# Two scaling passes of the last quantisation move to GpSimd, and the gate weights' block maxima move later

## The diff under test

GpSimd gets two products behind its work on the weights: `over = hid * inverse` for columns 0 to 384, and `hq = grid * scale` for columns 0 to 640. VectorE waits for the first ahead of the clamp and leaves out both. In layer 0, `largest(0, 0)` no longer stands inside the last group's product but behind it, and `largest(0, 1)`, which stood there, goes into step 0 of layer 1's attention.

```diff
+POOL_PARTS = 1
@@ gpsimd
+            first = slice(0, GU_AT[1])
+            pool.wait_ge(G["hid"], 1)
+            pool.wait_ge(G["inverse"], 1)
+            pool.tensor_tensor(blocks(over[:, first]), blocks(hid[:, first]),
+                               spread(blk[:, 5, 0:GU_AT[1] // BLK], GU_AT[1]), ALU.mult).then_inc(G["overfirst"], 1)
+            for part in range(POOL_PARTS):
+                cols = slice(DOWN_AT[part], DOWN_AT[part + 1])
+                pool.wait_ge(G["ongrid"], part + 1)
+                pool.tensor_tensor(blocks(hq[:, cols]), blocks(grid[:, cols]),
+                                   spread(blk[:, 2, cols.start // BLK:cols.stop // BLK], cols.stop - cols.start),
+                                   ALU.mult).then_inc(G["hq%d" % part], 1)
@@ vector, take_weighed, between the divisors' copy and the product
                 if L is L0 and g == L0.groups - 1:
-                    meanwhile0()
                     dve.wait_ge(s["pv"], g + 1)
@@ vector, behind layer 0's attention
-            def meanwhile0():
-
-                largest(0, 0)
             attention0()
-
-            largest(0, 1)
+            largest(0, 0)
@@ vector, between1(t)
+                if t == 0:
+                    largest(0, 1)
                 if t == 1:
                     largest(2, 1)
@@ vector, the end
-            inverse0 = scale_inverse(first)
+            dve.reciprocal(part(5, first), part(4, first)).then_inc(G["inverse"], 1)
             done(e4m3_1)
             least1 = scale_least(second, unscaled)
-            done(inverse0)
-            over_scale(first)
             done(least1)
             inverse1 = scale_inverse(second)
             done(inverse1)
             dve.sem_inc(G["hscale"], 1)
             done(over_scale(between))
+            dve.wait_ge(G["overfirst"], 1)
             clamp(over[:, 0:DOWN_AT[1]]).then_inc(G["clamped"], 1)
...
                 then(add_grid(over[:, cols], power[:, cols]))
+                if half < POOL_PARTS:
+                    off_grid(over[:, cols], power[:, cols], grid[:, cols]).then_inc(G["ongrid"], 1)
+                    continue
                 then(off_grid(over[:, cols], power[:, cols], grid[:, cols]))
```

More of the change, by code:

```diff
@@ L259, in build @@
             "wblkmax", "gmax", "wscale", "wover", "wsquare", "wgrid", "wfp4",
-            "y1", "wturned", "centred", "xq", "turn_xq", "xqT", "gu", "silu", "hid", "hscale", "clamped", "square", "hq0", "hq1", "turn_h", "hT0", "hT1", "down",
+            "y1", "wturned", "centred", "xq", "turn_xq", "xqT", "gu", "silu", "hid", "hscale", "inverse", "overfirst", "ongrid", "clamped", "square", "hq0", "hq1", "turn_h", "hT0", "hT1", "down",
             "final", "out")}
```

## What the kernel has to compute

```python
x = x + tanh(g_xattn[0]) * L0_xattn(layernorm(x), ctx, ctx, mask)      # 16 heads of 16
x = x + tanh(g_ffn[0])   * L0_ffn(layernorm(x))                        # ternary weights, int8 activations
x = x + tanh(g_xattn[1]) * L1_xattn(layernorm(x), ctx, ctx, fside)     # 16 heads of 64
x = x + tanh(g_ffn[1])   * L1_ffn(layernorm(x))                        # nvfp4 on weights and activations

def fake_quant_nvfp4(x, global_scale):          # blocks of 16
    amax = max(abs(xb), axis=-1)
    sc8 = e4m3(clip(amax / 6 * global_scale, 0, 448))
    dq = sc8 / global_scale
    a = clip(abs(xb) / dq, 0, 6)                # the kernel: "over", hid times an inverse per block
    return sign(xb) * FP4[a] * dq               # the kernel: "hq", grid times a scale per block

hidden = silu(nvfp4_linear(x, gate_w)) * nvfp4_linear(x, up_w)     # 128 x 1024 on each core
return nvfp4_linear(hidden, down_w)             # w: global_scale = 448 * 6 / max(abs(w))
```

## Where the time went without the edit

| | |
|---|---|
| time, median of 3 runs | 187.86 us (186.98 to 205.41) |
| the profiled execution's own time | 186.12 us |
| its span, slowest of 8 cores | 184.3 us |
| busy: PE, DVE, ACT, POOL | 95%, 77%, 65%, 32% |
| chain that ended last: PE, DVE, ACT, DMA | 73%, 14%, 4%, 4% |
| TensorE, last group's product of layer 0 | 57.56 to 59.91 us |
| TensorE, turn of columns 0 to 640 at the end | from 178.57 us |
| ScalarE, copy of these columns | 179.06 to 179.76 us |
| TensorE, turn of columns 640 to 1024 | from 180.38 us |
| VectorE, last residual | 181.70 to 182.18 us |

### Its profile

One profiled execution on the slowest core, in us unless ns is written; L12 is line 12 of the kernel. 1 busy time (PEld: TensorE's weight loads), 2 busy tenths in 40 slices (PEclk: granted clock), 3 DMA queues, 4 the chain that ended last, 5 costly groups with the idle time before them and its releaser, 6 DMA issues.

```text
span 184.3 us, 4315 instructions; the slowest of 8 cores (183.1 to 184.3 us)
## 1 busy us (share of the span) xinstructions
PE 174.5 (95%) x1699; PEld 146.4 (79%) x1700; DVE 141.8 (77%) x322; ACT 119.9 (65%) x210; POOL 58.3 (32%) x69
## 2 busy tenths in 40 slices
PE   7999799999999999999999999999999999987793
PEld 7747788777767889888897888978889898785682
DVE  2346998898898897884849999585938998795992
ACT  4358699998875146379467596675955797396440
POOL 8069000017806910000000745528143384300000
DMA  6846899999089500000000000000004100000001
GB/s 95 215 165 142 201 221 234 252 322 317 29 244 261 185 0 0 4 0 0 2 4 0 0 4 2 0 4 2 0 4 153 75 5 0 0 4 0 4 0 32
DMA packets 4452, 14.65 MB, mean 79 GB/s; under 512 B 848, under 2 KB 1360, under 8 KB 3536
## 3 DMA queue, kind: packets, MB, share of 16 engines
q1 hardware_dynamic: 4288, 14.30, 29.0%
q10 hardware_dynamic: 144, 0.07, 0.1%
HBM read 11.09 MB, written 0.13 MB: 61 GB/s over the span
## 4 chain that ended last, share of the span: by engine, by line
PE 73%; DVE 14%; ACT 4%; DMA 4%; issue 3%; SPq 1%; DVEq 0%
PE ps_t L569 12%; PE ps_o L681 11%; PE ps_j L552 8%; PE ps_s L630 7%; DMA t_ctxT<-ctxT_dram 4%; PE ps_s L563 4%; PE ps_s L612 3%; PE ps_t L563 3%; PE ps_s L552 3%; PE ps_j L563 2%; DVE t_probs L1171 2%; PE ps_s L737 2%; PE ps_t L838 2%; PE ps_s L863 2%; PE ps_o L552 2%
## 5 line engine op out<-in xcount | busy, mean ns | idle before, releaser
L921 ACT ACTIVATE t_probs<-t_probs,t_negmax 128x1024 f32<-128x1024 f32 x32 | 36.8, 1151 | 13.0 <-DVE t_negmax L1171 12.7
L933 ACT ACTIVATE t_pt<-ps_t 128x512 f32<-128x512 f32 x49 | 27.3, 596 | 5.2 <-PE ps_t L569 5.0
L569 PE MATMUL ps_t<-t_ident,t_probs 128*128 128x128 f32 x224 | 30.0, 274 | 0.4 <-DVE t_pt L1191 0.4
L569 PEld LDWEIGHTS ps_t<-t_ident,t_probs 128*128 128x128 f32 x224 | 25.6, 140 | 4.6 <-issue 1.0
L466 POOL TENSOR_SCALAR t_rec_wide<-t_rec 128x128 f32<-128x128 f32 x12 | 5.1, 426 | 59.5 <-DVE t_rec L1178 28.4
L681 PE MATMUL ps_o<-t_pt,t_v 128*64 128x128 f32 (+1 forms) x416 | 21.7, 277 | 0.3 <-issue 0.2
L1171 DVE CUSTOM_DVE_ANT_0 t_probs<-ps_s,t_mask_bias 128x1024 f32<-128x1024 f32 x16 | 19.4, 1220 | 2.5 <-PE ps_s L612 2.3
L1171 DVE CUSTOM_DVE_ANT_0 t_probs<-ps_s,t_fside 128x1024 f32<-128x1024 f32 x16 | 19.4, 1217 | 1.9 <-PE ps_s L630 1.8
L681 PEld LDWEIGHTS ps_o<-t_pt,t_v 128*64 128x64 f32 (+1 forms) x416 | 16.8, 124 | 4.9 <-issue 3.4
L493 POOL TENSOR_TENSOR t_w_fp<-t_w_fp,t_wblk 128x512 bf16<-128x512 bf16 x12 | 12.7, 1060 | 24.1 <-DVE t_w_fp L1423 24.1
L749 PE MATMUL ps_t<-t_clock 128*128 128x128 bf16 x258 | 17.3, 233 | 2.8 <-POOL t_clock L416 1.0
(11 more groups left out here) (273 smaller groups left out, 435.4 us busy)
## 6 DMA issues: line engine op xcount, KB each, us to landing
t_w_raw<-w_ff_dram SPq DMA_DIRECT2D x3, 1024.0 KB, 10.9
t_k<-t_k_hi SPq DMA_DIRECT2D x16, 128.0 KB, 3.0
t_ctxT<-ctxT_dram SPq DMA_DIRECT2D x2, 512.0 KB, 7.6
t_k<-t_k_lo SPq DMA_DIRECT2D x8, 128.0 KB, 3.5
t_wk<-wk_dram SPq DMA_DIRECT2D x1, 1024.0 KB, 9.2
t_wq<-wq_dram SPq DMA_DIRECT2D x1, 1024.0 KB, 8.7
t_wv<-wv_dram SPq DMA_DIRECT2D x1, 1024.0 KB, 11.9
t_wp<-wp_dram SPq DMA_DIRECT2D x1, 1024.0 KB, 5.8
```

The lines of the kernel that those rows point to most:

```text
L569: mm = pe.transpose(bank[:, i * P:(i + 1) * P], piece, eye)
L921: act.activation(probs[:, t % NB, :], probs[:, t % NB, :], ACT.Exp, scale=-1.0, bias=negmax[:, n, t:t + 1], accum_out=den[:, n, t:t + 1]). ...
L933: act.activation(pt[:, g % 2, t % L.side, chunks, :].rearrange("p c q -> p (c q)"), turn_bank(L, t, half)[0], ACT.Copy).then_inc(s["copyac ...
```

## Expected

TensorE was taken to fill most of the span, with short VectorE, ScalarE and TensorE chains deciding at the changed places. At the end 0.45 us gained and 0.6 lost made about 0.15 us slower; predicted 187.6 us, 186.6 to 188.7.

## On the chip

Change in run time: +0.6%.

| | before | after |
|---|---|---|
| time, median of 21 runs | 188.24 us | 189.45 us |
| ratio after / before, 95% interval | | 1.006 (1.0037 to 1.0083) |
| span of the profiled execution, slowest core | 184.3 us | 186.9 us |
| spans of the eight cores | 183.1 to 184.3 us | 183.8 to 186.9 us |
| from the start of layer 1's residual to the start of the last one | 21.24 to 21.26 us | 21.76 to 21.78 us |

The account below looks back on a forecast made before the run.

Parts of the forecast that it names:

- The product's term: Kernel's end: 640 columns take GpSimd about 1.33 us against VectorE's 0.82, plus hand-over; the path waits, 0.6 us lost.
- The hand-over: Kernel's end, scale product: passing the work from VectorE to GpSimd was put at some 0.1 us.
- The over-scale pass's term: Kernel's end: GpSimd takes 384 columns in about 0.8 us beside VectorE's work, so the clamp starts some 0.45 us earlier.
- The rival: GpSimd passes drawn out, 1.52 instead of 1.07 us, holding VectorE: 188.6 us; no chance of its own given.
- The end of layer 0: Last product starts earlier, but GpSimd's subtraction holds the bias addition: nearly nothing gained; unheld, 0.5 to 0.65 us.

## Afterwards

### Why the prediction was wrong: the product on GpSimd costs 0.74 us, not 0.6, and the pass that should pay for it brings 0.21, not 0.45

The change puts an over-scale pass of 384 columns and a scale product of 640 columns on GpSimd at the kernel's end and moves two block maxima. It made the kernel slower by 0.6% (1.0037 to 1.0083). I had forecast 187.6 us and no more than 188.7, by a sum of 0.15 us of loss at the end and nothing at the end of layer 0; the median was 189.45 us, beside 188.24 for the kernel before, whose median of three runs had been 187.86 when I made the forecast. "The end" below is the stretch between the residual additions of layer 1's attention and of its feed-forward part, the kernel's last two.

**The main cause is the scale product, and its sign was foreseen but not its size.** With that product alone put back on VectorE the kernel took 0.9993 of the time before; with that product alone on GpSimd it took 1.0071. The end, the same on all cores to 0.02 us, puts numbers on it: 21.25 us before, 21.99 with the product alone, 21.04 with the over-scale pass and the maxima but not the product, 21.77 with everything. So the product costs 0.74 us and the over-scale pass gives 0.21 back.

**The product's term was 0.6 and measured 0.74.** I had put 1.33 us for 640 columns on GpSimd in place of VectorE's 0.82, from GpSimd's rate on the weights, and 0.1 us for the hand-over. Alone it takes 1.27 us. But VectorE runs beside it, and then it takes 1.52 us. When VectorE was made to wait meanwhile, the end was 0.18 us shorter, and the kernel took 1.0022 of the time before. The hand-over was cheaper than estimated: GpSimd starts 0.05 us later than VectorE would.

**The over-scale pass's term was 0.45 and measured 0.21. This was the step that failed most.** I took it that VectorE's next operations would slide forward by the time freed and run beside GpSimd at full speed, so that the clamp behind them starts 0.45 us earlier. The reciprocal did start 0.38 us earlier. The pass over 256 columns behind it took 0.59 us in place of 0.42 while GpSimd worked in the same memory, and 0.38 less 0.17 is the 0.21 us that was left. GpSimd was done 0.31 us before the clamp and was not what it waited for.

**Both sizes have one mechanism, which I had named as a rival and left out of the sum.** The sum priced each engine's passes as if the other were idle. The rival was that GpSimd's passes are drawn out, as its slowest product on the weights was with 1.52 us, and hold VectorE meanwhile. It stood at 188.6 us, 1.0 us above the centre, and its mechanism is what the scale product showed. It missed that GpSimd's first pass, 0.84 us, would be near the forecast 0.8 and draw out VectorE's pass; and its 1.52 us was the length of a product of 512 columns, so that this number came back for 640 is luck. In these traces an operation of VectorE that reads SBUF alone is often drawn out when GpSimd works there too: 0.29 to 1.20 us for the bias addition, 0.42 to 0.59 for the over-scale pass, 0.56 to 1.51 for the pass onto the grid, and GpSimd's product from 1.27 to 1.52. Not all are: the reciprocal beside the first product took 0.40 us, and 0.39 before. Taking GpSimd's part away gave the short lengths back each time: the over-scale pass took 0.42 or 0.43 us on every core of the three kernels without GpSimd's pass beside it, and the pass onto the grid took 0.56 us on every core of those in which GpSimd had no scale product or VectorE waited for it. The Trainium skill, page "SBUF — State Buffer", section "SBUF: two separate sides", says that the pair of ports shared by VectorE and GpSimd is an "exclusive lock, not a bandwidth split": it is contended by a VectorE operation in a two-port mode, or by one with two inputs in SBUF beside a GpSimd operation that reads SBUF, and the one that starts first holds it to its end. The trace agrees in which operations suffered at the kernel's end, the two passes with two inputs and not the reciprocal with one. It agrees roughly where GpSimd came first: the pass onto the grid started at 178.69 us, GpSimd's product ended at 179.78, and the pass ended at 180.20, 0.42 us behind that, where it takes 0.56 us alone. It agrees less in two places: GpSimd's scale product lost 0.25 us although VectorE's operation had 0.39 us to go when it started, and the over-scale pass lost 0.17 us although GpSimd had 0.32 us to go. How much a partial overlap costs stays open.

**The end of layer 0 came as forecast.** The claim was that the bias addition, started earlier, would be held until GpSimd's subtraction was over. It took 1.20 us in place of 0.29, ended 0.08 us behind that subtraction, and the stretch from the third group's bias addition to layer 1's residual is 102.44 us as before. The maxima moved alone gave 1.0008 (0.9985 to 1.003). The maximum that went into layer 1 took 1.20 us ahead of an idle stretch of VectorE, which shrank from 3.21 to 2.08 us.

**The forecast's centre did not follow its sum.** The sum said 0.15 us slower, and yet 187.6 us lay 0.26 us under the median of the kernel before, 187.86. By its own sum it should have been 188.0. Another 0.38 us of the distance is no fault of the sum: over more runs the kernel before itself had a median of 188.24 us.

**About half of the measured 1.1 us is not on the path and was not foreseen.** The end explains 0.52 us. In the changed kernel and in the one with the product alone on GpSimd, the last load of instructions came late on 1 and 5 of 8 cores, in a repeat of the changed kernel on 2, and on three of these eight cores the wait for the output's store was 2.7 to 2.9 us in place of the 1.4 to 1.6 us of all others. On the mean of all cores' spans the kernel with the product alone was 0.37 us longer than its end explains and the repeat 0.16 us, while the four kernels without a late load lay within 0.05 us of what their end explains. With 14 more clock-keeping matmuls ahead of the turn the load came early on every core, and the kernel took 1.0024 (0.9999 to 1.005) in place of 1.0057 (1.0027 to 1.0087) with the same path. As the slowest of eight cores is measured, one such store is enough. This fits but isn't shown: the two intervals overlap, the repeat's profile had no long store, and one core of the changed kernel was as slow for another reason, a gap of 1.37 us on TensorE in layer 0. Why the load comes late is open. The Trainium skill, page "Runtime: NRT & Kernel Launch", section "Instruction fetch mechanics", says that engines fetch their code in blocks of 16 KiB while they execute; the traces show such a load at the end, 16 KB in size, and no run here shows which engine's it is.

### What to carry to other kernels

Before work of a busy engine goes to an idle one, ask whether the next step waits for that very result: a product that the path waits for costs the difference of the two engines (here 1.27 against 0.82 us), while one that is ready before it is needed adds no wait. If both engines then work in SBUF at once, price each at its drawn-out length, for the one that stays as well as for the one that leaves; making VectorE wait for GpSimd brought 0.18 us here. To read small changes, take the stretch between two instructions of the path on all cores: it told 0.2 us apart here, where the intervals of whole runs were 0.4 to 0.6 us wide to either side.

### What was not expected of the hardware

- The bias addition of 128 columns ended 3.16 to 3.20 us behind its predecessor's start whether it took 0.29, 0.56 or 1.20 us, each time some 0.1 us behind the end of GpSimd's subtraction, and the 0.95 us by which its start was brought forward were worth nothing.
- GpSimd took 1.27 us for 640 bf16 columns against VectorE's 0.82, and 0.84 us for 384 f32 columns against 0.56, 1.5 times in both cases; the second ran beside VectorE's work. For the first, its rate on the weights would give 1.33 us.
- A load of 16 KB of instructions that fell into the output's store of 128 KB went with a store longer by 1.3 to 1.5 us; one that fell behind the store cost nothing on that core.
- On one core of the changed kernel TensorE stood still for 1.37 us inside layer 0's last product, released by nothing that the profile shows; none of the kernel before's eight cores had such a gap there.
